# First layer's dinv*(sum + yd) + b0 of a graph network: from GpSimd and VectorE to VectorE alone

## The chip, the cores and the metric

The kernel runs on one core of one Trainium2 chip. The metric is the device time of the kernel in microseconds, as the median of several executions.

## The reference

For each of 16 graphs with 512 nodes and 128 features, two layers are computed; the change touches the first:

```
adj_hat = adj + eye(N);  d = sum(adj_hat, axis=-1) ** -0.5
H = (d[:, None] * adj_hat * d[None, :]) @ X
x = layernorm(X + relu(H @ W.T + b))
x = layernorm(x + second_layer(x))
```

The second layer has a convolution branch (a 1x1 and a 17-tap convolution along the nodes), a branch with a 512x512 matrix of distances that weights messages, and a gated update fed by both.

The kernel uses that the product with `adj + eye` is the product with `adj` plus its own input. With y = X W^T and yd = d * y, the first layer before the relu is d * (adj @ yd) + d * yd + b, or d * (adj @ yd + yd) + b.

## The kernel before, in words

The graphs go in eight pairs (pair, slot s = 0 or 1). Nodes lie on 128 partitions in NB = 4 blocks of D = 128 features, so a graph's node tile is 128x512. Everything is fp32; in the second layer the operands are split in a high and a low half, and a product is made of three matmuls (`split3`, lines 302 to 306).

All five engines run programs written out by hand, in order, and wait for each other by semaphores. In the body for a pair, the second layer of this pair and the first layer of the next are interleaved (TensorE lines 446 to 485, ScalarE 629 to 673, VectorE 924 to 986, GpSimd 1116 to 1133); `pair_loop` runs the bodies. Before the loop stands an opening for pair 0 on each engine (TensorE 487 to 499, VectorE 1021 to 1063, GpSimd 1135 to 1151), together with the preparation of the weights. SP issues all loads and stores; the order of the first ones stands in lines 278 to 292: adjN, xT and adjT of graph 0, xT of graph 1, adjN of graph 1 (after graph 0's degrees), columns, b0, xN of graph 0, adjT of graph 1, staged weights, biases, xN of graph 1, the taps.

The first layer of a graph goes through these steps:

- `degree` (ScalarE, 513): row sums; `degrees` (GpSimd, 1079, by `rsqrt`, line 1077): dinv, a power -0.5 over 128x4.
- `first_layer_in` (TensorE, 308): y. `scale_in` (VectorE, 729, line 732): yd = dinv * y, out of PSUM.
- `first_layer_adj` (TensorE, 316, line 321): adj @ yd, which waits for adjT and yd; it gives `l0_mm`.
- `first_layer_own` (GpSimd, 1082, lines 1088 and 1090): own = dinv * yd, then + b0, two operations over 128x512, into the tile `far` (here called own and z), which is free once the low halves of the pair before are made (`farl_ok`, `mixedl_ok`).
- `first_layer_out` (VectorE, 735, line 739): four block operations of 128x128, z = sum * dinv + own, with the sum in PSUM.
- `first_layer_sum` (742, line 746): relu and the addition of x. `first_layer_norm` (748, lines 716 to 722): statistics; `first_rsqrt` (GpSimd, 1092); `first_shift` (VectorE, 921, line 727); `x1_norm` (ScalarE, 525, line 510); then the transposes (TensorE, 325, line 328), which open the second layer.

In the opening VectorE does `scale_in(0, 0)`, `first_layer_out(0, 0)`, `scale_in(0, 1)`, small weights, and so on (1029 to 1033). In a body it does (943 to 956) both `scale_in`, `xc_lo` twice (line 881), `nm_lo(0)` (886), `first_layer_out`, `_sum` and `_norm` of graph 0, `first_layer_out(1)`, `first_shift(0)`, `nm_lo(1)`, then `_sum` and `_norm` of graph 1. On GpSimd the opening is dinv of graph 0, dinv of graph 1, own of graph 0, a power for the batch norms, rsqrt of graph 0, own of graph 1, rsqrt of graph 1 (1141 to 1148), then two sums of taps (1108, 1109).

Of the kernel before, what the change touches and what calls it, by code (L numbers as in the profile page):

```python
# [20 lines left out]
ALU = mybir.AluOpType  # L21

G, N, D, TAPS, SE = 16, 512, 128, 17, 3
P = 128
# [37 lines left out]
def after(pair, slot):  # L62

    return pair * 2 + (slot + 1)
# [12 lines left out]
def gnn_kernel(nc, t, out):  # L77
    ctx = ExitStack()
    with ctx:
# [3 lines left out]
        def sem(name):  # L83
            return ctx.enter_context(nc.semaphore(name))
# [20 lines left out]
        def two(name, shape, dt=FP32):  # L105
            return [sb(f"{name}{s}", shape, dt) for s in range(2)]
# [3 lines left out]
        xT = two("xT", [P, N])  # L110
        deg = two("deg", [P, NB])
        dinv = two("dinv", [P, NB])
        yd = two("yd", [P, NB, D])
        xN = y0 = x1N = two("xN", [P, NB, D])
        stats, stats1 = two("stats", [P, NB, 6]), two("stats1", [P, NB, 6])
        mv, mv1 = two("mv", [P, NB, 2]), two("mv1", [P, NB, 2])
# [10 lines left out]

        near = two("near", [P, 2, PW - 1])
        far = two("far", [P, PHASES, PW])
        own = z = [tile[:, :, 0:D] for tile in far]  # L130
        mixed = two("mixed", [P, PHASES, PW - 1])
        outN = [tile[:, :, 0:D] for tile in mixed]
        sig_h, sig_l = (
# [38 lines left out]
        def bank(i):  # L172
# [12 lines left out]
        xN_in = [sem(f"xN_in{s}") for s in range(2)]  # L185
        out_stored = [sem(f"out_stored{s}") for s in range(2)]

        deg_ok, dinv_ok, y_mm, yd_ok, l0_mm, scaled_ok, own_ok, z_ok, y0_ok = (sem(x) for x in (
            "deg_ok dinv_ok y_mm yd_ok l0_mm scaled_ok own_ok z_ok y0_ok").split())
        mv_ok, var_ok, rstd_ok, shift_ok, x1N_ok = (sem(x) for x in "mv_ok var_ok rstd_ok shift_ok x1N_ok".split())  # L190

        x1_mm, x1T_ok, x1h_ok, x1l_ok, c1_mm, h_ok, msg_mm, mb_ok, msg_ok = (sem(x) for x in (
# [516 lines left out]
        def _(dve):  # L709
# [24 lines left out]

            def first_layer_out(pair, s):
                dve.wait_ge(l0_mm, after(pair, s))
                dve.wait_ge(own_ok, after(pair, s))
                for b in range(NB):
                    i = nc.vector.scalar_tensor_tensor(z[s][:, b, :], bank(ADJ_BANK[s])[:, b * D:(b + 1) * D], dinv[s][:, b:b + 1],  # L739
                                                       own[s][:, b, :], ALU.mult, ALU.add).then_inc(z_ok, 1)  # L740

            def first_layer_sum(pair, s):

                dve.wait_ge(z_ok, NB * after(pair, s))
                dve.wait_ge(xN_in[s], loaded(pair))
                nc.vector.scalar_tensor_tensor(y0[s][:], z[s], 0.0, xN[s][:], ALU.max, ALU.add).then_inc(y0_ok, 1)

            def first_layer_norm(pair, s):
                dve.wait_ge(y0_ok, after(pair, s))
# [277 lines left out]
                one = nc.vector.memset(rowsL[:, s, :, 4 * SE:6 * SE], 1.0)  # L1027
            one.then_inc(rows_const, 2)
            scale_in(0, 0)
            first_layer_out(0, 0)  # L1030
            scale_in(0, 1)
            small_weights()
# [39 lines left out]
        @block.gpsimd  # L1072
        def _(pool):
            def rsqrt(out_, src, ready, done):

                pool.wait_ge(*ready)
                nc.gpsimd.tensor_tensor(out_, src, neg_half[:, 0:out_.shape[1]], ALU.pow).then_inc(done, 1)  # L1077

            def degrees(pair, s):
                rsqrt(dinv[s][:], deg[s][:], (deg_ok, after(pair, s)), dinv_ok)  # L1080

            def first_layer_own(pair, s, first):

                pool.wait_ge(yd_ok, after(pair, s))
                if not first:
                    pool.wait_ge(farl_ok, after(pair - 1, s))
                    pool.wait_ge(mixedl_ok, after(pair - 1, s))
                nc.gpsimd.tensor_tensor(own[s], yd[s][:], dinv[s][:].unsqueeze(2).to_broadcast([P, NB, D]), ALU.mult).then_inc(scaled_ok, 1)  # L1088
                pool.wait_ge(scaled_ok, after(pair, s))
                nc.gpsimd.tensor_tensor(own[s], own[s], b0_rep[:].unsqueeze(1).to_broadcast([P, NB, D]), ALU.add).then_inc(own_ok, 1)  # L1090

            def first_rsqrt(pair, s):
                rsqrt(rstd[s][:], rstd[s][:], (var_ok, after(pair, s)), rstd_ok)

            def second_rsqrt(pair, s):
                rsqrt(rstd1[s][:], rstd1[s][:], (var1_ok, after(pair, s)), rstd1_ok)

            def near_signals(pair, s, first):
                pool.wait_ge(h_ok, after(pair, s))
                if not first:  # L1100
                    pool.wait_ge(nearl_ok, after(pair - 1, s))
                h = hP[s]
                nc.gpsimd.tensor_tensor(near[s][:, 0, :], h[:, 2, 0:PW - 1], h[:, 3, 0:PW - 1], ALU.subtract)
                nc.gpsimd.tensor_tensor(near[s][:, 1, :], h[:, 3, 0:PW - 1], h[:, 0, 1:PW], ALU.subtract).then_inc(near_ok, 1)

            def near_tap_sums():
                pool.wait_ge(taps_in, 16)
                nc.gpsimd.tensor_tensor(w2_b1, w2[:, 0:TAPS - 1:PHASES, :], w2[:, 2:TAPS:PHASES, :], ALU.add).then_inc(near_taps, 1)
                nc.gpsimd.tensor_tensor(w2_b3, w2[:, 1:TAPS:PHASES, :], w2[:, 3:TAPS:PHASES, :], ALU.add).then_inc(near_taps, 1)

            def state_kept(pair, s, par):

                pool.wait_ge(factor_ok, after(pair, s))
                nc.gpsimd.tensor_tensor(kept[s], kept_factor[s], x1T[par][s], ALU.mult).then_inc(kept_ok, 1)  # L1114

            def body(pair, par, first=False, last=False):
                if not first:
                    state_kept(pair - 1, 1, 1 - par)
                if not last:
                    degrees(pair + 1, 0)  # L1120
                if not first:
                    second_rsqrt(pair - 1, 0)
                    second_rsqrt(pair - 1, 1)
                if not last:
                    degrees(pair + 1, 1)
                    first_layer_own(pair + 1, 0, False)
                    first_layer_own(pair + 1, 1, False)
                    first_rsqrt(pair + 1, 0)
                    first_rsqrt(pair + 1, 1)
                state_kept(pair, 0, par)  # L1130
                if not last:
                    near_signals(pair + 1, 0, False)
                    near_signals(pair + 1, 1, False)

            nc.gpsimd.memset(adjN[:, :, N:], 1.0)
            nc.gpsimd.memset(neg_half[:], -0.5).then_inc(half_ok, 1)
            for tile in hP:
                nc.gpsimd.memset(tile[:, :, 0:EDGE], 0.0)
                nc.gpsimd.memset(tile[:, :, EDGE + PT:PW], 0.0).then_inc(halo_ok, 1)
            pool.wait_ge(half_ok, 1)  # L1140
            degrees(0, 0)
            degrees(0, 1)
            pool.wait_ge(b0_in, 16)
            first_layer_own(0, 0, True)
            rsqrt(bn_tmp[:, 0:2], bn_tmp[:, 0:2], (fold_var, 1), fold_pow)
            first_rsqrt(0, 0)
            first_layer_own(0, 1, True)
            first_rsqrt(0, 1)
            near_tap_sums()
            near_signals(0, 0, True)  # L1150
            near_signals(0, 1, True)
            pair_loop(pool, body)
            state_kept(PAIRS - 1, 1, 1)
            for s in range(2):
                second_rsqrt(PAIRS - 1, s)
# [27 lines left out]
```

## Time and profile before

| | |
|---|---|
| median of 3 runs | 460.45 us (460.17 to 461.42) |
| the profiled execution | 461.43 us, span 459.6 us |
| TensorE busy | 417.5 us, 91% of the span |
| VectorE busy | 354.8 us, 77% |
| ScalarE busy | 258.3 us, 56% |
| GpSimd busy | 156.1 us, 34% |
| mean granted TensorE clock | 0.958 |

How to read it: the busy time of an engine is what its instructions took, without waits and semaphores. Matmuls overlap with weight loads, which are counted apart. The chain that ended last is followed back from the last instruction, at each step to what released it; what is not on it can be slow without cost. The granted clock is 1.00 at 2.4 GHz and 0.50 at 1.2 GHz. In the rows, PE is TensorE, DVE VectorE, ACT ScalarE, POOL GpSimd, and L732 is line 732. A row of several instructions (x4) gives the time from the first's start to the last's end in a timeline.

### The profile page before, as it was taken

How to read it: one execution, taken by the hardware profiler on the slowest of the kernel's cores; microseconds unless marked ns; L12 is line 12 of the kernel's file. 1: busy time of each engine (PE TensorE's matmuls, PEld its weight loads, DVE VectorE, ACT ScalarE, POOL GpSimd, SP SyncE). 2: the span in 40 equal slices, each digit the busy share in tenths (PEclk: the TensorE clock that was granted, in tenths of full speed). 3: DMA queues.
4: the chain of work that ended last, by engine and by line, in shares of the span. 5: the costliest groups of instructions: out<-in, count | busy, mean ns of one | idle time of the engine just before them, and what ended most of it. 6: DMA issues, size and time to landing. Idle time of an engine off the chain costs nothing.

```text
span 459.6 us, 7872 instructions
## 1 busy us (share of the span) xinstructions
PE 417.5 (91%) x2608; PEld 353.5 (77%) x2608; DVE 354.8 (77%) x890; ACT 258.3 (56%) x526; POOL 156.1 (34%) x141
## 2 busy tenths in 40 slices
PE   1565769999999999999999999999999999999990
PEld 1564768789977898789877998789878997789580
DVE  1157958589886998789877998789778988699744
ACT  3215666175746676376736666467727574665533
POOL 1244004232453317231553236222643245331212
PEclk9965879999999999999999999999999999999996
DMA  7942019020571018210752038100842053000101
GB/s 247 329 178 69 1 34 342 15 69 1 201 235 47 24 53 293 105 58 0 260 174 68 0 123 291 65 23 0 306 127 68 0 197 122 0 0 1 46 0 46
DMA packets 37124, 48.50 MB, mean 106 GB/s; under 512 B 1520, under 2 KB 18416, under 8 KB 36976
## 3 DMA queue, kind: packets, MB, share of 16 engines
q1 hardware_dynamic: 37104, 48.25, 30.5%
q8 instruction: 10, 0.16, 0.1%
q14 instruction: 10, 0.08, 0.1%
HBM read 44.05 MB, written 4.19 MB: 105 GB/s over the span
## 4 chain that ended last, share of the span: by engine, by line
PE 82%; DVE 6%; issue 3%; ACT 3%; POOL 2%; DMA 1%; DVEq 0%; POOLq 0%; ACTq 0%; SPq 0%
PE ps L304 16%; PE ps L305 16%; PE ps L306 16%; PE ps L321 12%; PE ps L407 10%; PE ps L348 3%; PE ps L312 3%; PE ps L328 2%; PE ps L400 2%; PE ps L443 1%; PE ps L358 1%; DMA adjN<-in_adjN 1%; DVE w2l L1019 1%; POOL rstd L1077 1%; ACT xN L510 1%
## 5 line engine op out<-in xcount | busy, mean ns | idle before, releaser
L304 PE MATMUL ps<-sig_h,w2h 128*128 128x256 f32 x320 | 94.6, 296 | 1.5 <-DVE w2l L1019 1.5
L305 PE MATMUL ps<-sig_l,w2h 128*128 128x256 f32 x320 | 92.3, 289 | 0.0
L306 PE MATMUL ps<-sig_h,w2l 128*128 128x256 f32 x320 | 92.3, 288 | 0.0
L1077 POOL TENSOR_TENSOR rstd<-rstd,neg_half 128x4 f32<-128x4 f32 x32 | 47.4, 1480 | 90.4 <-DVE rstd L722 90.4
L321 PEld LDWEIGHTS ps<-yd,adjT 128*128 128x128 f32 x512 | 63.0, 204 | 10.3 <-issue 9.1
L321 PE MATMUL ps<-yd,adjT 128*128 128x128 f32 x512 | 63.4, 288 | 6.5 <-DVE yd L732 6.5
L304 PEld LDWEIGHTS ps<-sig_h,w2h 128*128 128x128 f32 x320 | 62.4, 195 | 4.4 <-issue 4.1
L305 PEld LDWEIGHTS ps<-sig_l,w2h 128*128 128x128 f32 x320 | 62.1, 194 | 0.3
L306 PEld LDWEIGHTS ps<-sig_h,w2l 128*128 128x128 f32 x320 | 62.2, 194 | 0.0
L510 ACT ACTIVATE xN<-xN,shift,rstd 128x128 f32<-128x128 f32 x64 | 26.4, 485 | 61.6 <-DVE shift L727 61.6
L407 PE MATMUL ps<-em,msg 128*128 128x512 f32 x128 | 57.4, 592 | 0.0
L518 ACT ACTIVATE adjN<-adjN 128x513 f32<-128x513 f32 x64 | 39.5, 621 | 29.1 <-DMA adjN<-in_adjN 29.1
L1077 POOL TENSOR_TENSOR dinv<-deg,neg_half 128x4 f32<-128x4 f32 x16 | 16.1, 1009 | 103.6 <-ACT adjN L518 103.6
L1114 POOL TENSOR_TENSOR gate_tiles<-gate_tiles,x1T 128x512 f32<-128x512 f32 x16 | 23.9, 1494 | 57.0 <-DVE gate_tiles L905 57.0
L840 DVE TENSOR_TENSOR em<-em,adjT 128x2048 f32<-128x2048 f32 x16 | 36.7, 2291 | 6.2 <-ACT em L600 6.2
L600 ACT ACTIVATE em<-ps 128x2048 f32<-128x2048 f32 x16 | 30.0, 1875 | 20.0 <-PE ps L400 20.0
L407 PEld LDWEIGHTS ps<-em,msg 128*128 128x128 f32 x128 | 23.2, 190 | 23.4 <-issue 23.4
L881 DVE SCALAR_TENSOR_TENSOR xcl<-gc,xch 128x512 fp32r<-128x512 f32 x16 | 24.7, 1580 | 8.1 <-ACT xch L607 8.1
L739 DVE SCALAR_TENSOR_TENSOR far<-ps,dinv,far 128x128 f32<-128x128 f32 x64 | 17.9, 344 | 16.1 <-POOL far L1090 9.5
L510 ACT ACTIVATE mixed<-ps,shift,rstd 128x128 f32<-128x128 f32 x64 | 23.2, 457 | 7.4 <-DVE shift L727 7.4
L1088 POOL TENSOR_TENSOR far<-yd,dinv 128x512 f32<-128x512 f32 x16 | 21.6, 1351 | 6.8 <-DVE yd L732 6.8
L312 PE MATMUL ps<-first_weights,xT 128*128 128x128 f32 x128 | 16.8, 285 | 7.9 <-DMA xT<-in_xT 7.9
(129 smaller groups left out, 927.5 us busy)
## 6 DMA issues: line engine op xcount, KB each, us to landing
adjN<-in_adjN SPq DMA_DIRECT2D x16, 1024.0 KB, 5.5
adjT<-in_adjT SPq DMA_DIRECT2D x16, 1024.0 KB, 7.3
xT<-in_xT SPq DMA_DIRECT2D x16, 256.0 KB, 5.4
xN<-in_xN SPq DMA_DIRECT2D x16, 256.0 KB, 2.7
out<-mixed SPq DMA_DIRECT2D x16, 256.0 KB, 2.4
em<-in_w2T SPq DMA_DIRECT2D x1, 1088.0 KB, 12.0
gate_tiles<-in_staged SPq DMA_DIRECT2D x1, 640.0 KB, 10.4
first_weights<-in_first_weights SPq DMA_DIRECT2D x1, 128.0 KB, 2.1
```

The lines of the kernel that those rows point to most:

```text
L304: nc.tensor.matmul(o, wh, parts[0], start=start, stop=False)
L305: nc.tensor.matmul(o, wh, parts[1], start=False, stop=False)
L306: return nc.tensor.matmul(o, wl, parts[0], start=False, stop=stop)
L312: mm = nc.tensor.matmul(bank(Y_BANK[s])[:, b * D:(b + 1) * D], xT[s][:, b * P:(b + 1) * P], w0T, start=True, stop=True)
L321: mm = nc.tensor.matmul(bank(ADJ_BANK[s])[:, nb * D:(nb + 1) * D], adjT[s][:, mb, nb * P:(nb + 1) * P], yd[s][:, mb, :], start=mb == 0, st ...
L407: mm = nc.tensor.matmul(bank(GATHER_BANK[s]), msg[:, s, b, 0:D], em[s][:, b, :], start=b == 0, stop=b == NB - 1)
L510: i = nc.scalar.activation(out_[:, b, :], src[:, b, :], ACT.Identity, bias=sh[:, b:b + 1], scale=rs[:, b:b + 1])
L518: i = nc.scalar.activation(adjN[:, b, :], adjN[:, b, :], ACT.Copy, accum_out=deg[s][:, b:b + 1])
L600: nc.scalar.activation(em[s].rearrange("p a b -> p (a b)"), ps[:, 4:8, :].rearrange("p a b -> p (a b)"), ACT.Exp, scale=2.0).then_inc(exp_ ...
L840: nc.vector.tensor_tensor(em[s], em[s], adjT[s][:], ALU.mult).then_inc(em_ok, 1)
L881: nc.vector.scalar_tensor_tensor(natural(xcl[s][:]), gc[:, :, s, :].rearrange("p r i -> p i r"), 0.0, natural(xch[s][:].bitcast(FP32)), AL ...
L1077: nc.gpsimd.tensor_tensor(out_, src, neg_half[:, 0:out_.shape[1]], ALU.pow).then_inc(done, 1)
```

## The change

`first_layer_own` and its four GpSimd operations per pair are taken out, with their waits. VectorE's `first_layer_out` now adds yd to the sum (one operation over 128x512, from PSUM and SBUF, into yd's own tile, which now is z), and then multiplies by dinv and adds b0 in four block operations of 128x128 in place. VectorE waits for b0 once in the opening.

```diff
--- before.py
+++ after.py
@@ -110,7 +110,7 @@
         xT = two("xT", [P, N])
         deg = two("deg", [P, NB])
         dinv = two("dinv", [P, NB])
-        yd = two("yd", [P, NB, D])
+        yd = z = two("yd", [P, NB, D])
         xN = y0 = x1N = two("xN", [P, NB, D])
         stats, stats1 = two("stats", [P, NB, 6]), two("stats1", [P, NB, 6])
         mv, mv1 = two("mv", [P, NB, 2]), two("mv1", [P, NB, 2])
@@ -127,7 +127,6 @@
 
         near = two("near", [P, 2, PW - 1])
         far = two("far", [P, PHASES, PW])
-        own = z = [tile[:, :, 0:D] for tile in far]
         mixed = two("mixed", [P, PHASES, PW - 1])
         outN = [tile[:, :, 0:D] for tile in mixed]
         sig_h, sig_l = (
@@ -185,8 +184,8 @@
         xN_in = [sem(f"xN_in{s}") for s in range(2)]
         out_stored = [sem(f"out_stored{s}") for s in range(2)]
 
-        deg_ok, dinv_ok, y_mm, yd_ok, l0_mm, scaled_ok, own_ok, z_ok, y0_ok = (sem(x) for x in (
-            "deg_ok dinv_ok y_mm yd_ok l0_mm scaled_ok own_ok z_ok y0_ok").split())
+        deg_ok, dinv_ok, y_mm, yd_ok, l0_mm, sum_ok, z_ok, y0_ok = (sem(x) for x in (
+            "deg_ok dinv_ok y_mm yd_ok l0_mm sum_ok z_ok y0_ok").split())
         mv_ok, var_ok, rstd_ok, shift_ok, x1N_ok = (sem(x) for x in "mv_ok var_ok rstd_ok shift_ok x1N_ok".split())
 
         x1_mm, x1T_ok, x1h_ok, x1l_ok, c1_mm, h_ok, msg_mm, mb_ok, msg_ok = (sem(x) for x in (
@@ -734,16 +733,17 @@
 
             def first_layer_out(pair, s):
                 dve.wait_ge(l0_mm, after(pair, s))
-                dve.wait_ge(own_ok, after(pair, s))
+                nc.vector.tensor_tensor(z[s][:], blocks(bank(ADJ_BANK[s])), yd[s][:], ALU.add).then_inc(sum_ok, 1)
+                dve.wait_ge(sum_ok, after(pair, s))
                 for b in range(NB):
-                    i = nc.vector.scalar_tensor_tensor(z[s][:, b, :], bank(ADJ_BANK[s])[:, b * D:(b + 1) * D], dinv[s][:, b:b + 1],
-                                                       own[s][:, b, :], ALU.mult, ALU.add).then_inc(z_ok, 1)
+                    nc.vector.scalar_tensor_tensor(z[s][:, b, :], z[s][:, b, :], dinv[s][:, b:b + 1],
+                                                   b0_rep[:], ALU.mult, ALU.add).then_inc(z_ok, 1)
 
             def first_layer_sum(pair, s):
 
                 dve.wait_ge(z_ok, NB * after(pair, s))
                 dve.wait_ge(xN_in[s], loaded(pair))
-                nc.vector.scalar_tensor_tensor(y0[s][:], z[s], 0.0, xN[s][:], ALU.max, ALU.add).then_inc(y0_ok, 1)
+                nc.vector.scalar_tensor_tensor(y0[s][:], z[s][:], 0.0, xN[s][:], ALU.max, ALU.add).then_inc(y0_ok, 1)
 
             def first_layer_norm(pair, s):
                 dve.wait_ge(y0_ok, after(pair, s))
@@ -1027,6 +1027,7 @@
                 one = nc.vector.memset(rowsL[:, s, :, 4 * SE:6 * SE], 1.0)
             one.then_inc(rows_const, 2)
             scale_in(0, 0)
+            dve.wait_ge(b0_in, 16)
             first_layer_out(0, 0)
             scale_in(0, 1)
             small_weights()
@@ -1079,16 +1080,6 @@
             def degrees(pair, s):
                 rsqrt(dinv[s][:], deg[s][:], (deg_ok, after(pair, s)), dinv_ok)
 
-            def first_layer_own(pair, s, first):
-
-                pool.wait_ge(yd_ok, after(pair, s))
-                if not first:
-                    pool.wait_ge(farl_ok, after(pair - 1, s))
-                    pool.wait_ge(mixedl_ok, after(pair - 1, s))
-                nc.gpsimd.tensor_tensor(own[s], yd[s][:], dinv[s][:].unsqueeze(2).to_broadcast([P, NB, D]), ALU.mult).then_inc(scaled_ok, 1)
-                pool.wait_ge(scaled_ok, after(pair, s))
-                nc.gpsimd.tensor_tensor(own[s], own[s], b0_rep[:].unsqueeze(1).to_broadcast([P, NB, D]), ALU.add).then_inc(own_ok, 1)
-
             def first_rsqrt(pair, s):
                 rsqrt(rstd[s][:], rstd[s][:], (var_ok, after(pair, s)), rstd_ok)
 
@@ -1123,8 +1114,6 @@
                     second_rsqrt(pair - 1, 1)
                 if not last:
                     degrees(pair + 1, 1)
-                    first_layer_own(pair + 1, 0, False)
-                    first_layer_own(pair + 1, 1, False)
                     first_rsqrt(pair + 1, 0)
                     first_rsqrt(pair + 1, 1)
                 state_kept(pair, 0, par)
@@ -1140,11 +1129,8 @@
             pool.wait_ge(half_ok, 1)
             degrees(0, 0)
             degrees(0, 1)
-            pool.wait_ge(b0_in, 16)
-            first_layer_own(0, 0, True)
             rsqrt(bn_tmp[:, 0:2], bn_tmp[:, 0:2], (fold_var, 1), fold_pow)
             first_rsqrt(0, 0)
-            first_layer_own(0, 1, True)
             first_rsqrt(0, 1)
             near_tap_sums()
             near_signals(0, 0, True)
```

## Rows read from the trace of the kernel before

**Rows 1.** windows: PE, PEld, DVE, ACT, POOL busy (x count), PEclk, DMA share, GB/s
```profile
18.20:22.80 4.60, 0.00 (x0) 0.00 (x0) 1.81 (x8) 0.13 (x1) 2.59 (x3) 0.92 1.01 378
22.80:29.60 6.80, 6.70 (x32) 6.54 (x32) 2.08 (x12) 0.18 (x1) 4.35 (x4) 0.55 0.78 303
29.60:33.00 3.40, 0.00 (x0) 0.00 (x0) 3.30 (x15) 1.65 (x4) 0.00 (x0) 0.90 0.04 13
61.00:66.40 5.40, 5.37 (x25) 4.96 (x26) 2.29 (x1) 4.33 (x9) 0.06 (x1) 0.50 0.00 0
66.40:448.60 382.20, 379.95 (x2418) 319.66 (x2417) 314.77 (x769) 225.80 (x452) 138.53 (x114) 1.00 0.29 101
```

**Rows 2.** the chain that ended last, opening: start us, us, what
```profile
17.59 1.01 POOL dinv L1077
18.60 1.02 POOL far L1088
...
19.69 1.19 POOL far L1090
...
22.11 0.61 DVE yd L732
...
29.59 1.13 DVE far L739 x4
```

**Rows 3.** VectorE's groups by form: count | busy us, mean ns | idle before
```profile
L739 DVE SCALAR_TENSOR_TENSOR far<-ps,dinv,far 128x128 f32<-128x128 f32 x64 | 17.9, 344 | 16.1 <-POOL far L1090 9.5 <-PE ps L321 6.7
...
L732 DVE TENSOR_TENSOR yd<-ps,dinv 128x512 f32<-128x512 f32 x16 | 10.4, 684 | 8.7 <-POOL dinv L1077 8.7
...
L1019 DVE SCALAR_TENSOR_TENSOR w1l<-gate_tiles,w1h 128x128 fp32r<-128x128 f32 x1 | 0.3, 286 | 0.0
```

**Rows 4.** timeline of VectorE, one steady pair: start us, us, line, operation [idle before]
```profile
235.47 1.11 DVE L739 SCALAR_TENSOR_TENSOR far<-ps,dinv,far 128x128 f32<-128x128 f32 x4
...
238.88 1.13 DVE L739 SCALAR_TENSOR_TENSOR far<-ps,dinv,far 128x128 f32<-128x128 f32 x4
...
242.46 0.69 DVE L886 TENSOR_TENSOR nml<-ps,nmh 128x512 fp32r<-128x512 f32 x1 [2.20 <-ACT nmh L612]
```

**Rows 5.** windows of VectorE's line 881 alone, a steady pair and the last
```profile
231.70:235.00 3.30, 3.20 (x2) 1.00 0.93 267
432.50:434.60 2.10, 2.05 (x2) 1.00 0.00 0
```

**Rows 6.** timelines of GpSimd and ScalarE, the same steady pair
```profile
239.05 1.02 POOL L1077 TENSOR_TENSOR rstd<-rstd,neg_half 128x4 f32<-128x4 f32 x1 [3.10 <-DVE rstd L722]
...
240.30 1.65 ACT L510 ACTIVATE xN<-xN,shift,rstd 128x128 f32<-128x128 f32 x4 [7.09 <-DVE shift L727]
```

**Rows 7.** timeline of TensorE, opening and the same steady pair
```profile
11.67 5.52 PE L321 MATMUL ps<-yd,adjT 128*128 128x128 f32 x32 [1.75 <-DVE yd L732]
...
22.86 6.70 PE L321 MATMUL ps<-yd,adjT 128*128 128x128 f32 x32 [4.77 <-DVE yd L732]
...
230.87 7.31 PE L321 MATMUL ps<-yd,adjT 128*128 128x128 f32 x64
...
243.55 0.60 PE L328 MATMUL ps<-first_weights,xN 128*128 128x128 f32 x4
```

**Rows 8.** issues on SP's queue, and us from issue to landing of each
```profile
10.63 0.43 SPq L285 DMA_DIRECT2D b_rep<-in_b  x1
...
11.73 0.51 SPq L258 DMA_DIRECT2D adjT<-in_adjT  x1
...
b_rep<-in_b SPq DMA_DIRECT2D x1, 64.0 KB, 5.9
...
adjT<-in_adjT SPq DMA_DIRECT2D x1, 1024.0 KB, 9.3
```

**Rows 9.** timelines of GpSimd and VectorE around 36 us
```profile
35.98 1.73 POOL L1109 TENSOR_TENSOR gate_tiles<-em 128x512 f32<-128x512 f32 x1
...
36.49 1.23 DVE L727 SCALAR_TENSOR_TENSOR shift<-mv,rstd 128x4 f32<-128x4 f32 x1
```

## The prediction

> **What bounds the kernel now.** I read the busy table by stretch first [rows 1]. From 66.4 to 448.6 us TensorE is busy for 379.95 of 382.2 us at the full granted clock, and VectorE for 314.77. So in this long stretch, most of the span, nothing but TensorE's own work counts, whatever VectorE does, as long as no operand comes late. What is left is the opening, up to about 61 us, and there TensorE is idle from 18.2 to 22.8 us and again from 29.6 to 33.0 [rows 1]. The chain that ended last [rows 2] says what these 4.6 idle us wait for: GpSimd's power for graph 1's degrees until 18.60, then GpSimd's two operations of `first_layer_own` for graph 0 (18.60 to 20.88), then VectorE's four blocks of `first_layer_out(0, 0)`, then `scale_in(0, 1)` (22.11 to 22.72), which stands behind the blocks in VectorE's order, and then the second adjacency product at 22.86. After that product the chain is VectorE (29.59) and alternates between VectorE, ScalarE and TensorE, with no wait for data from memory, up to the first full pair. Whatever the opening gains, the whole kernel gains, unless it is given back.
>
> **The change in the steady pairs: nothing.** Removed per graph are two GpSimd operations over 128x512 and nothing else on that engine; added on VectorE is one addition over 128x512 that reads a PSUM bank and an SBUF tile; its nearest row is `scale_in`, the same shape from PSUM, 684 ns [rows 3]. The four block operations stay, but read two SBUF tiles instead of PSUM and SBUF. Of four PSUM blocks the trace has 344 ns each [rows 3] and 1.11 us together [rows 4], so they start (1.11 - 0.344) / 3 = 0.255 us apart. The nearest SBUF-only form of this operation and width is 286 ns [rows 3], 0.058 less, so four are 3 x 0.197 + 0.286 = 0.88 us. With a semaphore gap of 0.04 the new set is 0.68 + 0.04 + 0.88 = 1.60 us against 1.11: **0.49 us more per graph**, 16 graphs, about 8 us of VectorE busy in all. Bounds: 0.1 (the addition half hidden behind other waits) to 1.4 (below).
>
> Who waits for it in a steady pair? Behind `first_layer_out(pair+1, 1)` on VectorE stand `first_shift(0)`, and then `nm_lo(1)`, before which VectorE is idle for 2.20 us [rows 4]. The set of graph 1 started at 238.88 [rows 4]; 0.98 us more for both graphs would end inside that idle time. The shift releases ScalarE's four blocks at 240.30, 1.65 us [rows 6], for the transposes that TensorE reaches at 243.55 [rows 7]: 1.6 us of slack. In addition VectorE may get time back: `xc_lo`'s two operations take 3.20 us at 231.74, beside GpSimd's own-operations, and 2.05 us in the last pair, which has none of these [rows 5]. That would be 1.15 us ahead of graph 0's set. So I cost the steady pairs at nothing: the cover is TensorE's own queue of work, and if the cover were gone the price would be some part of 1 us in each of 7 pairs.
>
> The waits of GpSimd on `farl_ok` and `mixedl_ok` go too; nothing stood behind them that TensorE was short of. `z` now lies in `yd`, which VectorE rewrites only later in its own order, after TensorE has finished reading it (`l0_mm`). No DMA is moved on SP's queue, and none is issued elsewhere. The new wait on `b0_in` in VectorE's order: b0 was issued at 10.63 and took 5.9 us [rows 8], so it lies there at 16.5, before graph 0's product ends at 11.67 + 5.52 = 17.19 [rows 7]. Cost nothing; if b0 came later, `scale_in(0, 1)` would wait behind it.
>
> **The change in the opening, step by step.** (a) Graph 0's product ends at 17.19; the addition runs to 17.9, the four blocks to 18.8. But GpSimd runs its power from 17.59 to 18.60 [rows 2], and this trace shows that such operations get in each other's way: a 128x4 shift of VectorE takes 1.23 us from 36.49 while GpSimd works on the tap sums from 35.98 for 1.73 [rows 9]. If the blocks wait it out, they end at 19.5. (b) `scale_in(0, 1)` needs dinv (18.60) and takes 0.68 us: yd is there between 19.5 and 20.2 instead of 22.72. (c) What is late next is the product's other operand: adjT of graph 1 was issued at 11.73 and landed 9.3 us later [rows 8], at 21.03. So TensorE starts at about **21.1 instead of 22.86 [rows 7]: 1.75 us**. The extra 0.49 us of graph 0, and the possible conflict, are hidden under this load, with about 0.9 us to spare. (d) How long the second product takes depends on TensorE's clock. It took 6.70 us [rows 7] at 1.2 GHz (mean granted clock 0.55 from 22.8 to 29.6 [rows 1]), since the clock fell during the idle time before. The first product took 5.52 us, and at 2.4 GHz two products take 7.31 in the steady pairs [rows 7], 3.66 each. Now the idle time is 3.0 instead of 4.8 us and some or all of the product can run at the higher level. Ends: 6.70 and 3.66. I take 5.52, the nearest row, a product that ran across a change of pace: **1.18 us**. (e) Behind this product the extra VectorE time of graph 1 is on the path: **-0.49 us**. (f) All that follows (normalization, transposes, first convolution, weight halves) hangs on this chain and moves with it. The loads don't hold it: from 29.6 to 33.0 us the DMA engines are all but idle (0.04) [rows 1], so the taps, which VectorE first reads 8 us later, have landed.
>
> Sum: 1.75 + 1.18 - 0.49 = **2.44 us** off. The profiled execution took 461.43 us (its span 459.6 and 1.8 around it), so it would come to 459.0. It is 0.98 us above the median of the three runs shown, 460.45, and above all three, so I take the sum off the median: **458.0 us**.
>
> The Trainium skill, "SBUF — State Buffer", section "Who interferes with whom", has a rule against this change: a VectorE instruction with two SBUF inputs and a GpSimd instruction that reads SBUF exclude each other for the whole of one of them, and one with a single SBUF input does not. By that rule the blocks, which read PSUM before, can now be blocked. The slow shift beside GpSimd's tap sums agrees with it.
>
> **The rivals.** (A) The forecast: 458.0, chance 0.50. (B) The clock falls in the shortened idle time too, and the product stays at 6.70: gain 1.75 - 0.49 = 1.26, 459.2 us. For it: 3.0 us of idle time is not short against the 3.4 us from 29.6 to 33.0, in which the clock began to fall (mean 0.90 [rows 1]). Chance 0.14. (C) The clock never falls: 3.66, gain 1.26 + 3.04 = 4.3, 456.1 us; for it speaks that the clock fell only towards the end of the idle time before (mean 0.92 from 18.2 to 22.8 [rows 1]), against it the same 3.4 us. Chance 0.20. (D) The gain is given back: from 61.0 to 66.4 the first conv products run at half the clock [rows 1]. If the rise that ends this does not move with the work, up to 2.4 us more of it run at half pace, some 1.2 us lost; with B's 1.26 nothing is left, 460.4 us. Chance 0.09. (E) Slower: the blocks of graph 1 now meet GpSimd's rsqrt of graph 0, which begins as graph 1's set does (239.05 for 1.02 us [rows 6]; the set at 238.88 [rows 4]). If the conflict stretches the set as far as `xc_lo` is stretched (3.20 / 2.05 = 1.56 [rows 5]), a set is 2.5 us, 1.4 more than before, for both graphs 2.8, and with graph 1's shift behind both, ScalarE's blocks end near 245.0 instead of 241.95: a hole of 1.4 us before the transposes at 243.55, in each of 7 pairs, 9.8 us, less 2.4 won in the opening: 467.9 us. It decides only from 1.6 us of delay on; simply waiting out one rsqrt stays below that (0.98 + 0.4 us, with `xc_lo` as slow as before). Chance 0.07. That rule of the skill's page is the mechanism of E; the trace bears out the conflict, not its size here.
>
> **How the numbers follow.** About 0.3%, 1.4 us, is what a measurement of this kernel can tell from no change. A and C are faster by more than that: 0.70. B and D are within: 0.23. E: 0.07. The range takes in C at the low end and nearly D at the high one: 456.0 to 460.2; it leaves out E and the edges.
>
> **What would show it.** In the new profile: the second product's first matmul at 21.1, released by the load of adjT and not by yd; its length between 3.7 and 6.7 and the clock in it; yd of graph 1 before 20.3; VectorE about 8 us busier less what `xc_lo` gets back (3.20 to about 2.05 per pair), so nearly unchanged from the 314.77 of the long stretch; GpSimd with less than its 138.53 there; the half-clock stretch of the first full pair and all behind it some 2.4 us earlier; the long stretch as long as before and no wait of TensorE for ScalarE's normalized blocks. It is wrong if the product starts before 21 or after 22, if the time between it and the first full pair changes by over 1 us, or if the steady stretch grows.

## The result and the profile after

The changed kernel takes 457.56 us (457.43 to 460.16, 5 runs) against 460.17 us of the kernel before (460.08 to 461.42, 5 runs) in the same comparison; the ratio is 0.9948, 95% interval 0.9929 to 0.9967. It was run twice more beside the experiments: 0.9959 (0.9942 to 0.9977) and 0.9964 (0.9946 to 0.9981), 12 runs each. All three intervals lie below 1, and by the medians it is faster by 1.6 to 2.6 us. The profiled execution took 460.16 us, span 458.4, 1.27 less than the profiled one of before; it was the slowest of its five runs, whose other four took 457.43 to 457.98.

The line numbers differ from those of before by one or a few. The busy stretches, in the columns of [rows 1]:

```profile
21.10:27.00 5.90, 5.12 (x31) 5.12 (x32) 1.33 (x9) 0.31 (x1) 1.44 (x2) 0.71 1.05 385
...
58.00:66.00 8.00, 6.46 (x38) 5.67 (x39) 4.35 (x4) 5.82 (x14) 1.02 (x1) 0.65 0.02 5
```
```profile
63.80:446.00 382.20, 380.04 (x2422) 319.94 (x2421) 315.69 (x783) 226.94 (x456) 97.73 (x86) 1.00 0.30 101
```

The long stretch, taken from the end of the half-clock part again and as long as in [rows 1], 382.2 us, has the same TensorE busy time, 380.04 us, 0.92 more of VectorE, and 40.8 us less of GpSimd. TensorE's waits from 64 to 446 us are those of before, one of 0.4 us for `nml` and 1.8 us of nothing that the profile shows.

The chain that ended last, in the opening (columns as in [rows 2]):

```profile
12.09 9.74 DMA adjT<-in_adjT
...
21.88 5.48 PE ps L320 x32
27.39 0.70 DVE yd L736
...
28.11 1.14 DVE yd L739 x4
...
29.70 0.17 DVE shift L726
```

Here is the bound that took the place of the old one: where GpSimd's operations and VectorE's blocks stood in [rows 2], one load stands, adjT of graph 1 from its issue at 12.09 to 21.84. The timelines of VectorE and TensorE say the same, and what the new set costs:

```profile
17.77 0.69 DVE L736 TENSOR_TENSOR yd<-ps,yd 128x512 f32<-128x512 f32 x1 [5.87 <-PE ps L320]
18.50 1.14 DVE L739 SCALAR_TENSOR_TENSOR yd<-yd,dinv,b_rep 128x128 f32<-128x128 f32 x4
19.55 0.68 DVE L731 TENSOR_TENSOR yd<-ps,dinv 128x512 f32<-128x512 f32 x1
```
```profile
12.05 5.62 PE L320 MATMUL ps<-yd,adjT 128*128 128x128 f32 x32 [1.77 <-DVE yd L731]
...
21.88 5.47 PE L320 MATMUL ps<-yd,adjT 128*128 128x128 f32 x32 [3.32 <-DMA adjT<-in_adjT]
```

yd of graph 1 is complete at 20.23, before at 22.72; the product starts 1.65 us later, released by the load, and takes 5.47 us. The product's own windows (columns as in [rows 1]) show the clock at 2.4 GHz, then at 1.2, then at 2.4 again:

```profile
21.90:22.60 0.70, 0.70 (x6) 0.70 (x7) 0.55 (x5) 0.00 (x0) 0.00 (x0) 1.00 1.14 394
22.70:26.00 3.30, 3.30 (x18) 3.30 (x17) 0.00 (x0) 0.31 (x1) 0.93 (x1) 0.50 1.02 394
26.10:27.30 1.20, 1.20 (x11) 1.06 (x10) 0.00 (x0) 0.00 (x0) 0.00 (x0) 1.00 1.02 381
```

Graph 1's set of addition and four blocks is 0.69 + 0.03 + 1.14 = 1.86 us long and not 1.60. VectorE's groups by form (columns as in [rows 3]):

```profile
L739 DVE SCALAR_TENSOR_TENSOR yd<-yd,dinv,b_rep 128x128 f32<-128x128 f32 x64 | 18.2, 347 | 0.6
...
L736 DVE TENSOR_TENSOR yd<-ps,yd 128x512 f32<-128x512 f32 x16 | 11.0, 688 | 15.4 <-PE ps L320 15.4
```

The steady pair (VectorE, ScalarE, TensorE; columns as in [rows 4, 6, 7]):

```profile
229.26 2.07 DVE L881 SCALAR_TENSOR_TENSOR xcl<-gc,xch 128x512 fp32r<-128x512 f32 x2 [0.93 <-ACT xch L606]
...
236.72 0.68 DVE L736 TENSOR_TENSOR yd<-ps,yd 128x512 f32<-128x512 f32 x1
237.44 1.14 DVE L739 SCALAR_TENSOR_TENSOR yd<-yd,dinv,b_rep 128x128 f32<-128x128 f32 x4
...
240.85 0.69 DVE L886 TENSOR_TENSOR nml<-ps,nmh 128x512 fp32r<-128x512 f32 x1 [2.20 <-ACT nmh L611]
```
```profile
238.69 1.65 ACT L509 ACTIVATE xN<-xN,shift,rstd 128x128 f32<-128x128 f32 x4 [7.97 <-DVE shift L726]
```
```profile
241.46 0.60 PE L327 MATMUL ps<-first_weights,xN 128*128 128x128 f32 x4
```

`xc_lo` takes 2.07 us instead of 3.20 [rows 5]. ScalarE's blocks end at 240.34, TensorE comes to the transposes at 241.46: 1.12 us of slack where there were 1.60, and no wait of TensorE. VectorE's idle time before `nm_lo(1)` is 2.20 us, as before.

### The profile page after: what moved, and what is told of

Its sections match the earlier page's. It is cut to its first block, busy times and chain, and to the rows that moved or that the text cites. A ratio compares the mean times of both kernels' runs of the same rounds, so it can differ in the third digit from the quotient of the medians.

```text
span 458.4 us, 7823 instructions
## 1 busy us (share of the span) xinstructions
PE 415.7 (91%) x2608; PEld 351.2 (77%) x2608; DVE 356.6 (78%) x906; ACT 258.4 (56%) x526; POOL 111.3 (24%) x109
## 4 chain that ended last, share of the span: by engine, by line
PE 82%; DVE 6%; DMA 3%; ACT 3%; issue 2%; POOL 1%; SPq 0%; DVEq 0%; POOLq 0%; ACTq 0%
PE ps L303 16%; PE ps L304 16%; PE ps L305 16%; PE ps L320 12%; PE ps L406 10%; PE ps L347 3%; PE ps L311 3%; DMA adjT<-in_adjT 2%; PE ps L327 2%; PE ps L399 2%; PE ps L442 1%; DMA adjN<-in_adjN 1%; PE ps L357 1%; DVE w2l L1019 1%; POOL rstd L1078 1%
## 5 line engine op out<-in xcount | busy, mean ns | idle before, releaser
L303 PE MATMUL ps<-sig_h,w2h 128*128 128x256 f32 x320 | 93.5, 292 | 1.2 <-DVE w2l L1019 1.2
L305 PE MATMUL ps<-sig_h,w2l 128*128 128x256 f32 x320 | 91.3, 285 | 0.0
L320 PEld LDWEIGHTS ps<-yd,adjT 128*128 128x128 f32 x512 | 61.9, 201 | 8.9 <-issue 3.9
L320 PE MATMUL ps<-yd,adjT 128*128 128x128 f32 x512 | 62.2, 285 | 5.1 <-DMA adjT<-in_adjT 3.3
L303 PEld LDWEIGHTS ps<-sig_h,w2h 128*128 128x128 f32 x320 | 61.4, 192 | 4.2 <-issue 3.9
L304 PEld LDWEIGHTS ps<-sig_l,w2h 128*128 128x128 f32 x320 | 61.1, 191 | 0.3
L305 PEld LDWEIGHTS ps<-sig_h,w2l 128*128 128x128 f32 x320 | 61.1, 191 | 0.0
L303 PE MATMUL ps<-x1h,whhh 128*128 128x512 f32 x48 | 23.5, 490 | 0.4 <-DVE nml L886 0.4
L886 DVE TENSOR_TENSOR nml<-ps,nmh 128x512 fp32r<-128x512 f32 x16 | 11.0, 686 | 16.6 <-ACT nmh L611 16.6
L736 DVE TENSOR_TENSOR yd<-ps,yd 128x512 f32<-128x512 f32 x16 | 11.0, 688 | 15.4 <-PE ps L320 15.4
```

Of the source, the lines that this page charges most:

```text
L303: nc.tensor.matmul(o, wh, parts[0], start=start, stop=False)
L304: nc.tensor.matmul(o, wh, parts[1], start=False, stop=False)
L305: return nc.tensor.matmul(o, wl, parts[0], start=False, stop=stop)
L320: mm = nc.tensor.matmul(bank(ADJ_BANK[s])[:, nb * D:(nb + 1) * D], adjT[s][:, mb, nb * P:(nb + 1) * P], yd[s][:, mb, :], start=mb == 0, st ...
```

## The experiments

My theory was that the gain is one of the opening alone, made by the place of graph 1's `scale_in` in VectorE's queue behind GpSimd's work for graph 0, and bounded by the load of adjT. The rivals: it comes from the conflict between the two engines that goes in the steady pairs; or GpSimd's work costs by itself and not by its place. Every ratio is to the kernel before, run beside it; runs of different sections were in part made on different chips.

A table of the profiled executions helps to read them: when the second product starts and how long it takes, when the first distance product of the first full pair starts (61.03 before), and the span from there to the end, all in us.

| kernel | product starts | takes | distance product | from there to the end |
|---|---|---|---|---|
| before | 22.86 | 6.70 | 61.03 | 398.6 |
| changed | 21.88 | 5.47 | 59.54 | 398.9 |
| after_again | 21.98 | 5.39 | 59.58 | 398.4 |
| after_third | 20.69 | 5.47 | 58.35 | 398.6 |
| opening_only | 21.75 | 5.47 | 59.40 | 398.7 |
| bodies_only | 23.20 | 6.73 | 61.41 | 399.4 |
| order_only | 21.69 | 5.46 | 59.58 | 397.9 |
| order_own_early | 21.56 | 5.47 | 58.47 | 398.5 |
| edges_next | 21.29 | 3.81 | 57.29 | 399.2 |
| edges_early_order | 21.33 | 5.44 | 58.97 | 398.4 |
| edges_next_order | 20.02 | 3.81 | 56.02 | 398.1 |
| old_form_all | 19.94 | 3.81 | 57.18 | 398.3 |

The last column hardly moves (397.9 to 399.4): what the opening gains arrives at the end, to within its spread of 1.5 us. This spread, and that of one kernel's executions (457.4 to 460.9 for the changed one), is as large as the effect, which is why medians and intervals of several rounds decide and not one profile.

### The changed kernel again: after_again and after_third

No edit. 

> The changed kernel once more, as the measure for the others and for a second look at the clock. My theory (the gain is made in the opening, by graph 1's adjacency product starting when its adjT lands instead of when GpSimd and VectorE are through with graph 0): 457.4 to 458.2 us, ratio 0.994 to 0.995; second product's start at 21 to 22 us, released by the load; product 3.7 to 6.7 us long. Where the start and the length differ from the first profile's 21.88 and 5.47, that tells how much of the spread between executions is load and clock.

Measured: 459.30 us against 461.23, ratio 0.9959 (0.9942 to 0.9977), less of a gain than the 0.994 to 0.995 expected.

> The changed kernel again, on the chip of this call, so that the others can be set against it: 0.9945 to 0.996, and the product's start at 21.5 to 22, released by the load.

Measured: 459.07 us against 460.69, ratio 0.9964 (0.9946 to 0.9981). The product started at 20.69, earlier than I expected, and before the 21 that the prediction had named as a sign of being wrong; the load was issued earlier in this execution (11.25 for 12.09) and landed faster. In all three profiles the load releases it; from issue to landing it took 9.7, 10.2 and 9.4 us. The length is 5.4 to 5.5 us each time.

### The opening alone, the bodies alone: opening_only, bodies_only

opening_only, against the kernel before:

```diff
-            def first_layer_out(pair, s):
+            def first_layer_out(pair, s, opening=False):
                 dve.wait_ge(l0_mm, after(pair, s))
-                dve.wait_ge(own_ok, after(pair, s))
+                if opening:
+                    nc.vector.tensor_tensor(yd[s][:], blocks(bank(ADJ_BANK[s])), yd[s][:], ALU.add).then_inc(sum_ok, 1)
+                    dve.wait_ge(sum_ok, s + 1)
+                    for b in range(NB):
+                        nc.vector.scalar_tensor_tensor(yd[s][:, b, :], yd[s][:, b, :], dinv[s][:, b:b + 1],
+                                                       b0_rep[:], ALU.mult, ALU.add).then_inc(z_ok, 1)
+                    return
...
-            first_layer_own(0, 0, True)
...
-            first_layer_own(0, 1, True)
```

bodies_only has `if not opening`, and instead of the last two lines loses `first_layer_own(pair + 1, 0, False)` and `first_layer_own(pair + 1, 1, False)` in GpSimd's body.

> The new form in the opening (pair 0) alone; in the bodies GpSimd's two operations per graph and the old block operations stay. My theory (all of the gain comes from the opening): as the changed kernel, 457.4 to 458.2 us, with line 881's two operations back at 3.2 us per pair and the long stretch unchanged. Rival (the gain comes from the conflict between GpSimd and VectorE that goes in the steady pairs): 460.2 us, as the kernel before.

> The reverse: the opening as before, the new form in the bodies alone. My theory: 460.0 to 460.5 us, no gain, although line 881 falls from 3.2 to 2.05 us per pair. Rival (gain made in the steady pairs): 457.6 us.

Measured: opening_only 458.26 us, ratio 0.9946 (0.9927 to 0.9965); bodies_only 460.94, ratio 1.0000 (0.9986 to 1.0014). The whole gain is in the opening. In bodies_only one operation of `xc_lo` takes 1.06 us on the mean, as in the changed kernel, and 1.58 in opening_only, and nothing comes of it; the product starts at 23.20 behind VectorE's yd, as before. The rival of the steady pairs falls. Both times lie just above what was expected, on a chip where the kernel before took 461.23.

### Only the order: order_only, order_own_early

Both have the first part, order_own_early the second as well:

```diff
-            first_layer_out(0, 0)
             scale_in(0, 1)
+            first_layer_out(0, 0)
...
             first_layer_own(0, 0, True)
+            first_layer_own(0, 1, True)
             rsqrt(bn_tmp[:, 0:2], bn_tmp[:, 0:2], (fold_var, 1), fold_pow)
             first_rsqrt(0, 0)
-            first_layer_own(0, 1, True)
```

> The kernel before, but with VectorE's scale_in for graph 1 ahead of graph 0's block operations in the opening; no arithmetic moved. My theory (what counts is when yd of graph 1 is there): yd at about 19.4 us, the product starts when its adjT lands, 21 to 22 us, and since the addition of graph 1 (0.75 us dearer as a set) isn't there, 0 to 0.75 us better than the changed kernel, unless GpSimd's own-operations of graph 1, queued behind its other work, are late: 456.8 to 458.0 us. Rival (the GpSimd work itself, not its place in VectorE's queue, costs the time): 460 us.

Measured: 460.14 us against 461.23, ratio 0.9981 (0.9968 to 0.9995). The product starts at 21.69 when the load lands, as in the changed kernel, and still, by the ratios, only a third to a half of the gain came, and not the 456.8 to 458.0 expected. VectorE in its profile:

```profile
18.90 0.69 DVE L732 TENSOR_TENSOR yd<-ps,dinv 128x512 f32<-128x512 f32 x1 [7.19 <-POOL dinv L1077]
21.25 1.13 DVE L739 SCALAR_TENSOR_TENSOR far<-ps,dinv,far 128x128 f32<-128x128 f32 x4 [1.66 <-POOL far L1090]
...
28.15 1.13 DVE L739 SCALAR_TENSOR_TENSOR far<-ps,dinv,far 128x128 f32<-128x128 f32 x4 [3.47 <-POOL far L1090]
```

The product ended at 27.15, and the blocks of graph 1 waited for GpSimd's own until 28.15. In this execution that wait costs about what the addition costs the changed kernel: graph 0's shift comes at 29.72, in the changed one at 29.70. Where the product ends earlier, the wait would be longer; that this is why the median gains less is argued, no profile shows it. So I moved GpSimd's own of graph 1 too.

> The kernel before, with scale_in of graph 1 ahead of graph 0's blocks (as order_only) and, on GpSimd, graph 1's two own-operations ahead of the power for the batch norms and graph 0's rsqrt. order_only gave 0.9981 only; in its profile the second product ends at 27.15, but graph 1's blocks wait until 28.15 for GpSimd, which does own of graph 1 last. Theory: that wait is what it lacks; with own done by 23.5 it goes, and since the set of graph 1 is 0.75 us shorter than in the changed kernel, the time is that of the changed kernel or up to 0.8 us better: ratio 0.993 to 0.995. Price of the edit: graph 0's rsqrt comes after it on GpSimd, but has time until the product's end. Rival (the arithmetic on GpSimd costs something else): 0.998 again.

Measured: 457.67 us against 460.69, ratio 0.9931 (0.9911 to 0.9950), beside 0.9964 of the changed kernel on the same chip. The blocks of graph 1 then start right behind the product:

```profile
27.06 1.13 DVE L739 SCALAR_TENSOR_TENSOR far<-ps,dinv,far 128x128 f32<-128x128 f32 x4 [1.21 <-PE ps L321]
```

With not one operation moved between the engines, the change's whole gain is there, so GpSimd's work did not cost by itself. The intervals of the two overlap, so that it is better than the changed kernel is likely, not shown.

### The load: edges_early_order, edges_next, edges_next_order, old_form_all

SP's queue in edges_next, edges_next_order and old_form_all:

```diff
             load_degrees(0, 1, True)
-            sync.dma_start(columns[:], t["columns"]).then_inc(columns_in, 16)
             sync.dma_start(b0_rep[:], t["b0"].partition_broadcast(P)).then_inc(b0_in, 16)
+            load_edges(0, 1, False)
+            sync.dma_start(columns[:], t["columns"]).then_inc(columns_in, 16)
             load_nodes(0, 0, False)
-            load_edges(0, 1, False)
```

These edits also put the load of b0 ahead of that of columns. In edges_early_order `load_edges(0, 1, False)` stands one line higher still, ahead of `load_degrees(0, 1, True)`, and the rest is as before.

edges_early_order and edges_next_order are the changed kernel with VectorE's order from above as well; edges_next is the changed kernel with the loads alone; old_form_all is order_own_early with these loads.

> The changed kernel, with graph 1's adjT issued ahead of graph 1's degrees (at about 3.7 instead of 12.1 us; it waits for nothing), and scale_in of graph 1 ahead of graph 0's addition and blocks on VectorE. The load then lands by 14 us and cannot hold the product; but it stands before adjN of graph 1 in the DMA engines, so its row sums, dinv and yd come later, by 0.5 to 2 us. My theory: the product starts at yd, 20 to 21.5 us: 456.0 to 457.5 us, ratio 0.991 to 0.994. If the bound was not the load: no change against the changed kernel.

Measured: 457.69 us, ratio 0.9930 (0.9911 to 0.9949). The load no longer holds the product, but adjN of graph 1 comes later behind it: dinv starts at 19.39 and not 18.08, and the product at 21.33, where the changed kernel has 21.88. Most of what one load gains the other loses:

```profile
21.33 5.44 PE L320 MATMUL ps<-yd,adjT 128*128 128x128 f32 x32 [3.40 <-DVE yd L731]
```

The ratio is near that of order_own_early, and its interval overlaps that of the changed kernel.

> The changed kernel, with the load of graph 1's adjT issued two places earlier on SP's queue, right behind graph 1's degrees and b0, ahead of columns and xN of graph 0 (0.34 MB less in front of it). If the second product now starts when this load lands, as the new trace says, it starts about 1 us earlier, at 20.7 to 21.0 us, just behind yd (20.2): 456.5 to 457.2 us on a chip where the changed kernel takes 457.6, ratio to before 0.992 to 0.993. If the start is set by something else, no change: 0.995.

Measured: 456.93 us, ratio 0.9914 (0.9896 to 0.9932). Released by yd this time (TensorE, columns as in [rows 7]):

```profile
11.89 6.67 PE L320 MATMUL ps<-yd,adjT 128*128 128x128 f32 x32 [1.75 <-DVE yd L731]
18.41 1.06 PE L311 MATMUL ps<-first_weights,xT 128*128 128x128 f32 x8
21.29 3.81 PE L320 MATMUL ps<-yd,adjT 128*128 128x128 f32 x32 [1.82 <-DVE yd L731]
```

The first product was slow in this execution (6.67 us), so graph 0's set and yd of graph 1 behind it came at 21.1. After 1.82 us of idle time the clock was still at 2.4 GHz (granted 1.00 from 21.3 to 25.1), and the second product took 3.81 us; in the changed kernel TensorE had been idle for 3.32 us (3.94 and 3.43 in the repeats), and most of the product ran at 1.2 GHz. That it is the idle time and not the time of the start, edges_early_order shows: it started at 21.33, 0.04 us later, behind 3.40 us of idle time, and took 5.44 us.

> The changed kernel with both: graph 1's adjT issued two places earlier, and scale_in of graph 1 ahead of graph 0's addition and blocks. With the early load the product was released by yd at 21.29, behind graph 0's set of 1.8 us. Theory: yd at 19.3 to 20.0, product at 20.0 to 20.8 (the load lands near 19.5 to 20.5): 456.2 to 456.9 us where the kernel before takes 460.6, ratio 0.990 to 0.992. Rival (graph 0's normalization, now later by 0.7 us, takes its place on the path, or the load is again last): as edges_next, 0.9914.

Measured: 456.35 us against 460.69, ratio 0.9904 (0.9885 to 0.9924): **the fastest version by its median**, and better than both kernels; its interval does not touch that of the changed kernel on the same chip (0.9946 to 0.9981). The intervals of order_own_early, edges_next and old_form_all overlap it. yd at 19.87, the product at 20.02 for 3.81 us, graph 0's shift at 26.18 instead of 29.70.

> No arithmetic moved: the kernel before, with the three changes of place in the opening (scale_in of graph 1 ahead of graph 0's blocks, GpSimd's own of graph 1 ahead of its powers, graph 1's adjT issued two places earlier). If the change's addition on VectorE is only a cost (0.75 us behind graph 1's product) and its gain was one of order, this is the fastest of all: ratio 0.988 to 0.990, 455.3 to 456.2 us. Rival (GpSimd's operations in the opening cost as much elsewhere, by the sum for graph 0 waiting for own until 21 us): as edges_next_order, 0.9904, or worse.

Measured: 457.33 us against 460.52, ratio 0.9925 (0.9906 to 0.9944): not the fastest, so the rival is right here. Its product ends at 23.75, and then VectorE and GpSimd are not through with graph 0 (timelines of GpSimd and VectorE):

```profile
22.41 1.18 POOL L1090 TENSOR_TENSOR far<-far,b_rep 128x512 f32<-128x512 f32 x1
...
25.92 1.01 POOL L1077 TENSOR_TENSOR rstd<-rstd,neg_half 128x4 f32<-128x4 f32 x1 [1.07 <-DVE rstd L722]
```
```profile
21.45 1.13 DVE L739 SCALAR_TENSOR_TENSOR far<-ps,dinv,far 128x128 f32<-128x128 f32 x4 [1.66 <-POOL far L1090]
22.50 1.12 DVE L994 TENSOR_SCALAR bn_tmp<-columns 128x2 f32<-128x2 f32 x1
...
25.76 1.13 DVE L739 SCALAR_TENSOR_TENSOR far<-ps,dinv,far 128x128 f32<-128x128 f32 x4
```

Graph 0's blocks wait for own until 21.45, `small_weights` takes 1.12 us beside GpSimd's addition instead of 0.16, graph 1's blocks start at 25.76, 2 us behind the product's end, and the shift comes at 27.33, where edges_next_order has it at 26.18. Once the product is early, GpSimd's share in graph 0 is the bound in these profiles, and giving it up gains 1.15 us up to the shift. The intervals of these two overlap at 0.9906 to 0.9924; the traces show the order, the times alone do not.

### The slack of the steady pairs: four_more

```diff
                     first_layer_out(pair + 1, 1)
+                    for i in range(4):
+                        nc.vector.tensor_tensor(far[1][:, :, 0:D], b0_rep[:].unsqueeze(1).to_broadcast([P, NB, D]),
+                                                b0_rep[:].unsqueeze(1).to_broadcast([P, NB, D]), ALU.add).then_inc(more_ok, 1)
+                        dve.wait_ge(more_ok, of_pair(pair, i, 4))
                     first_shift(pair + 1, 0)
```

> The changed kernel, with four more additions over 128x512 on VectorE behind graph 1's block operations in every body (each writes a scratch tile, 4 x 0.73 = 2.9 us per pair, ahead of graph 0's shift). It asks how far the steady pairs were from rival E. From the changed kernel's trace: ScalarE's blocks end at 240.34, TensorE comes to the transposes at 241.46, so 1.1 us are free and 1.8 us per pair should show as a wait of TensorE for xN, in 7 pairs: 12.6 us more than the changed kernel, ratio to before 1.022 (1.018 to 1.026). If VectorE's time in this place were hidden in general (the idle 2.2 us before nm_lo(1) taking it all), only 0.7 us per pair: 5 us, 1.005. If the steady pairs are hidden altogether: 0.995.

Measured: 476.66 us against 460.63, ratio 1.0341 (1.0322 to 1.0361), more than the upper end. TensorE's waits (us in total, times, longest):

```profile
PE ps L328 <- ACT xN L510: 17.0, 9, 4.2
...
PE ps L304 <- issue: 4.9, 7, 0.7
```

17.0 us of waits for xN are 5.4 in the opening and 11.6 in the seven pairs, 1.66 each, against 1.8 expected. But each pair also has 0.7 us of "issue" where it had 0.26, and ScalarE's work behind the late blocks is pushed together. So the slack is real and near 1.1 us, and past it a delay costs more than itself: 17 to 18 us in all against the 0.9948 to 0.9964 of the changed kernel, some 2.5 per pair, where the added 2.86 us go 1.7 beyond the slack.

### The price of a block: blocks_constant

```diff
-                    nc.vector.scalar_tensor_tensor(z[s][:, b, :], z[s][:, b, :], dinv[s][:, b:b + 1],
+                    nc.vector.scalar_tensor_tensor(z[s][:, b, :], z[s][:, b, :], 0.25,
                                                    b0_rep[:], ALU.mult, ALU.add).then_inc(z_ok, 1)
```

> The changed kernel, with the constant 0.25 in place of dinv in the block operations; the last scaling by dinv is left out, all else is the same. The four blocks took 346 ns each, not the 286 of the row that I took them from, which has a constant where these have a column of dinv. If the column is the price: 286 ns each, four in 0.88 to 0.90 instead of 1.14 us, and 0.25 us per graph. If two SBUF inputs with the broadcast b0 or the in-place write are the price: still 346.

The kernel leaves out the last scaling by dinv. Measured (one execution; VectorE's groups by form):

```profile
L739 DVE SCALAR_TENSOR_TENSOR yd<-yd,b_rep 128x128 f32<-128x128 f32 x64 | 14.3, 285 | 0.5
```

285 ns against 347, and four in 0.90 us against 1.14. The column of dinv as the factor is the price.

## Why the prediction was right, and where it missed

The forecast was the median less 2.44 us, 458.0; measured was 2.61 less, 457.56, and 1.9 and 1.6 less in the two repeats. The direction, the range and the place of the gain held, but two of the three terms, the start of the product (c) and the set of graph 1 (e), were mis-sized, and in the profile the three add up to 1.46 us and not 2.44. That the first result comes so close to the forecast is in part luck; the repeats lie nearer to that smaller sum.

- **Steady pairs, nothing**: right. bodies_only shows it (1.0000), and the cover is the one named, TensorE's own work, with 1.1 us of slack (four_more). The return of 1.15 us from `xc_lo` was right as well (3.20 to 2.07) and worth nothing, as said.
- **(a) graph 0's set**: I let the blocks wait for GpSimd's power. They did not: the four take 1.14 us from 18.50 while the power runs from 18.08 to 19.09, and no block in the kernel took over 352 ns. The conflict behind rival E did not touch these blocks beside GpSimd's powers; what a longer GpSimd operation would do to them is not shown.
- **(b) yd at 19.5 to 20.2**: 20.23, just past it. **(c) the load is late next, start at 21.1**: right in what releases the product; the time was 21.88, so the term was 0.98 us in this profile instead of 1.75. I had taken the landing of one execution (9.3 us); the nine other profiles with this order of loads have 9.4 to 10.2, and the issue itself came 0.36 us later.
- **(d) the product at 5.52**: 5.47, 5.39 and 5.47 us, each with a part at 1.2 GHz and the rest at 2.4, as the windows above show for the first of them. That this is so near to 5.52 is luck. The row it was taken from, graph 0's product, had the granted clock at 1.00 from its start to its end, and 13 matmuls in its first half and 23 in the second; why it starts slowly is open (in edges_next it took 6.67 us, at 1.00 as well). Windows of the kernel before:

```profile
11.67:14.50 2.83, 2.83 (x13) 2.83 (x14) 0.00 (x0) 0.00 (x0) 0.00 (x0) 1.00 1.03 351
14.50:17.19 2.69, 2.69 (x23) 2.69 (x22) 0.00 (x0) 2.25 (x7) 0.00 (x0) 1.00 0.78 211
```

  Rivals B and C did not occur in these profiles; C's length, nearly (3.81 for 3.66), appears in the experiments when the idle time is 0.9 to 2.0 us.
- **(e) the set of graph 1, 0.49**: 0.75 us. This is the step that was wrong by its reasoning: I priced a block with a column of factors by a row with a constant. The conclusion that SBUF sources are cheaper than PSUM by 0.06 us was not one about the source at all.
- **(f) all behind moves with it**: the terms measured give 0.98 + 1.23 - 0.75 = 1.46, graph 0's shift came 31.16 - 29.70 = 1.46 earlier, and the distance product 1.49. D, the half-clock stretch that stays behind, did not happen; it ended near 63.6 (a mean clock of 0.65 from 58 to 66 us is 5.6 us at half clock) instead of near 66.4. So it moved by 2.8 us, more than the work, and 4.1 us of work fell into it (59.54 to 63.6) instead of 5.4: some 0.6 us won that the forecast did not have. Together that moved the steady pairs by 2.09 us (the transposes of [rows 7] at 241.46).
- That the profiled executions differ by 1.27 us and the medians by 2.61 stays open. The profiled execution was the slowest of five, with a mean granted clock of 0.960 where the others have 0.961 to 0.971, so clock and loads may account for it; one profile per kernel can't say.

Some of the 2.09 us was given back at the very end, where TensorE waited 0.41 us longer for VectorE and its last transposes, at half clock, took 0.40 more; first the kernel before, then the changed one (timelines of TensorE):

```profile
451.70 0.71 PE L443 MATMUL ps<-first_weights,gate_tiles 128*128 128x128 f32 x4 [3.19 <-DVE gate_tiles L912]
```
```profile
450.07 1.11 PE L442 MATMUL ps<-first_weights,gate_tiles 128*128 128x128 f32 x4 [3.60 <-DVE gate_tiles L912]
```

E's price was right in kind: a delay beyond the slack shows in each pair, and more than one to one. Its mechanism, a conflict of the blocks with GpSimd's rsqrt, did not occur.

The Trainium skill, "SBUF — State Buffer", section "Who interferes with whom", has VectorE instructions with two SBUF inputs and GpSimd instructions that read SBUF exclude each other for the whole of one. `xc_lo`, which has two such inputs, agrees beside GpSimd's own-operations (3.20 to 2.07 us once they are gone); the blocks beside the 128x4 power do not (1.14 us beside it for graph 0 in the opening, and 1.14 without for graph 1), and there the measurement decides.

## What to carry to other kernels

When work is moved from one engine to another and the time falls, try the same order of the queues with the work where it was: here the gain of the change was that one operation, graph 1's `scale_in`, no longer stood behind a wait for a slow engine, and swapping two lines and moving a third gives as much. Before putting a figure on a gain in an opening, ask what lands when; the bound behind the removed one was a load issued behind smaller ones that nobody needed yet. Take the price of an operation from a row with the same kinds of operands, a column or a constant as the factor included.

## What the runs showed of the hardware that was not expected

- VectorE's multiply-and-add over 128x128 takes 346 ns with a column as the factor and 285 with a constant; with the column it makes no difference whether the first input lies in PSUM (344 ns) or SBUF (347).
- The second product, 32 passes each time, took 5.4 to 5.5 us after 2.8 to 3.9 us of idle time, 6.7 after 4.8 to 5.0, and 3.81 after 0.9 to 2.0: where a later start lengthens TensorE's idle time, it costs twice, by itself and by the clock that falls meanwhile.
- A VectorE operation over 128x2 took 1.12 us instead of 0.16 beside a GpSimd addition over 128x512 (in old_form_all and order_own_early), while four of 128x128 beside a GpSimd power over 128x4 took no longer.
